# Transposing part of the attention probabilities on TensorE instead of by DMA

### What is the reference?

```python
# n = 2048 tokens, 8 heads of 64, windows of 512; each window sees itself and the one before it
bq = q.reshape(b, h, w, WINDOW, d) * QK_SCALE
bk, bv = (look_around(bk), look_around(bv))      # 512 -> 1024 keys (none before window 0)
sim = jnp.einsum('bhwid,bhwjd->bhwij', bq, bk)
mask = (i < j) | (i > j + WINDOW) | (j == -1)
attn = jax.nn.softmax(jnp.where(mask, -big, sim), axis=-1)
out = jnp.einsum('bhwij,bhwjd->bhwid', attn, bv)
x = x + out.reshape(b, n, INNER) @ wo
# then: layernorm, w1, gelu gate, w2
```

### What does the change do?

From step 16 on (windows 1 to 3 of both layers, 96 steps in all), the DMA transpose takes only the first six of the ten blocks. The last four (all of them of the second head) are transposed by TensorE: four products of a 128x128 block of PB with the identity into one bank of the pair 6 and 7, planned 2.12 steps after the step's own scores. ScalarE copies the 512 columns to PT (planned at 2.5 steps). The bank goes through the same ring as AV, wo and fill. AV waits for the copies too, and the exponentials that overwrite a PB wait for the products that read it. `by_pe` returns only head 1, so that VectorE's branch of the copy is never taken. The diff, cut to its core:

```diff
@@ plan_attention
+        for i in range(64):
+            for u in self.by_pe(l, i):
+                pe.append((i + 2.12 + 0.01 * u, "pt", (i, u)))
...
+            elif kind == "pt":
+                key, end = ("pt", g), tm + 0.9
+                self.npt[g[1]][l, g[0]] = len(self.npt[g[1]])
+                (act if g[1] else dve).append((g[0] + 2.5, "pt_ev", g))
...
+    def by_pe(self, l, i):
+        return [1] if i >= 16 else []
+
+    def wait_pt(self, e, name, l, i):
+        for u in range(2):
+            n = sum(key <= (l, i) for key in self.npt[u])
+            if n:
+                e.wait_ge(self.S(f"{name}{u}"), n)
@@ wait_ring
+        elif kind == "pt":
+            e.wait_ge(self.S(f"pt_ev{g[1]}"), self.npt[g[1]][l, g[0]] + 1)
@@ pe_att, AV
+                self.wait_pt(e, "pt_ev", l, 4 * n + 3)
@@ pe_att
+            elif what == "pt":
+                i, u = g
+                e.wait_ge(S("a_norm"), 64 * l + i + 1)
+                self.wait_ring(e, l, self.before[l][("pt", g)])
+                bank = P[:, self.bank[l][("pt", g)], :]
+                for j in range(4):
+                    b = 768 * u + 128 * j
+                    m = e.matmul(bank[:, j * 128:(j + 1) * 128],
+                                 self.PB[i % 3][:, b:b + 128], ident,
+                                 start=(j == 0), stop=(j == 3))
+                m.then_inc(S(f"pt_mm{u}"), 1)
@@
+    def evict_pt(self, l, i, u):
+        b = (i % 4) * 10 + 6 * u
+        return (self.PT[(i // 4) % 2][:, b:b + 4, :].rearrange("p a b -> p (a b)"),
+                self.P[:, self.bank[l][("pt", (i, u))], :])
@@ act_att, exp
                     e.wait_ge(S(f"tp{i % 3}"), 16 * (self.tpc(l, i) - 1))
+                    self.wait_pt(e, "pt_mm", *((l, i - 3) if i >= 3 else (l - 1, 63)))
@@ act_att
+            elif what == "pt_ev":
+                i, u = g
+                e.wait_ge(S(f"pt_mm{u}"), self.npt[u][l, i] + 1)
+                e.wait_ge(S("a_o"), 16 * l + i // 4 - 1)
+                dst, src = self.evict_pt(l, i, u)
+                e.activation(dst, src, AF.Identity).then_inc(S(f"pt_ev{u}"), 1)
@@ sp_att
-                e.dma_start_transpose(out=self.PT[n % 2][:, it * 10:it * 10 + nb, :],
-                                      in_=self.PB[i % 3][:, 0:nb * 128]
+                lo, hi = {0: (0, nb), 1: (0, 6), 2: (4, 6)}[len(self.by_pe(l, i))]
+                e.dma_start_transpose(out=self.PT[n % 2][:, it * 10 + lo:it * 10 + hi, :],
+                                      in_=self.PB[i % 3][:, lo * 128:hi * 128]
                                       ).then_inc(S(f"tp{i % 3}"), 16)
```

More of the change, by code:

```diff
@@ L144, in __init__ @@
         self.ring_last = {}
+        self.npt = [{}, {}]
         for l in range(2):
@@ L1186, in dve_att @@
                 m.then_inc(S("a_norm"), 1)
+            elif what == "pt_ev":
[3 more added lines that the diff above has]
+                dst, src = self.evict_pt(l, i, u)
+                e.tensor_copy(dst, src).then_inc(S(f"pt_ev{u}"), 1)
             elif what == "wo_add":
```

### Where does the old version spend its time?

One profiled execution on the slowest core, in us unless ns is written; L12 is line 12 of the kernel. 1 busy time (PEld: TensorE's weight loads), 2 busy tenths in 40 slices (PEclk: granted clock), 3 DMA queues, 4 the chain that ended last, 5 costly groups with the idle time before them and its releaser, 6 DMA issues.

```text
span 2269.5 us, 29209 instructions; the slowest of 8 cores (2255.3 to 2269.5 us)
## 1 busy us (share of the span) xinstructions
PE 2028.1 (89%) x9744; PEld 877.1 (39%) x9744; DVE 916.9 (40%) x1529; ACT 710.7 (31%) x1259; POOL 453.7 (20%) x739
## 2 busy tenths in 40 slices
PE   4999999999999887779999999995556799999998
PEld 1333444444443333234444444441222344444443
DVE  3413457922222476632222223445677432222334
ACT  2321124333333465532121211113554421212212
POOL 3312400010000022224110131100133341100453
PEclk9999999999999999889999999996677799999999
DMA  8643804573305698876741445553999748520464
GB/s 161 124 56 51 218 20 60 90 93 38 39 10 114 139 211 194 173 162 105 109 66 24 96 132 123 116 112 59 174 189 205 173 96 118 75 33 10 176 222 176
DMA packets 409833, 257.76 MB, mean 114 GB/s; under 512 B 291092, under 2 KB 369174, under 8 KB 409688
## 3 DMA queue, kind: packets, MB, share of 16 engines
q1 hardware_dynamic: 321864, 183.78, 34.1%
q0 software_dynamic: 87824, 72.12, 21.7%
HBM read 199.75 MB, written 50.34 MB: 110 GB/s over the span
## 4 chain that ended last, share of the span: by engine, by line
PE 74%; DMA 9%; issue 5%; DVE 4%; ACT 3%; POOL 2%; SPq 2%; DVEq 0%; ACTq 0%; POOLq 0%
PE P L1454 24%; PE P L1563 14%; PE P L950 10%; DMA PT<-PB 6%; PE P L660 5%; PE P L633 4%; PE P L1141 4%; PE P L1587 3%; PE P L845 2%; DMA NTT<-NB 2%; PE P L857 1%; ACT Y L1269 1%; ACT PB L1230 1%; DVE AM L1172 1%; SPq L1287 1%
## 5 line engine op out<-in xcount | busy, mean ns | idle before, releaser
L1454 PE MATMUL P<-NTT,W 128*128 128x512 bf16 x2752 | 600.3, 381 | 6.7 <-POOL NTT L1327 4.0
L1454 PEld LDWEIGHTS P<-NTT,W 128*128 128x128 bf16 x2752 | 269.6, 98 | 334.6 <-issue 14.0
L1563 PE MATMUL P<-W,PR 128*128 128x512 bf16 (+1 forms) x1408 | 318.1, 380 | 0.0
L1488 DVE SCALAR_TENSOR_TENSOR PR<-P,CF,GE 128x512 bf16<-128x512 f32 (+1 forms) x176 | 131.7, 750 | 449.4 <-ACT GE L1471 441.7
L1471 ACT ACTIVATE GE<-P,CF 128x512 bf16<-128x512 f32 x168 | 115.5, 689 | 446.1 <-PE P L1454 446.1
L1230 ACT ACTIVATE PB<-P,AM 128x640 bf16<-128x640 f32 (+4 forms) x256 | 183.9, 724 | 196.4 <-DVE ARZ L1180 101.2
L950 PE MATMUL P<-NTT,WH 128*128 128x512 bf16 x1024 | 221.2, 379 | 0.8 <-ACT V L877 0.8
L1172 DVE TENSOR_REDUCE AM<-P 128x2 f32<-128x1280 f32 (+4 forms) x128 | 168.9, 1320 | 130.5 <-PE P L1051 69.9
L1563 PEld LDWEIGHTS P<-W,PR 128*128 128x128 bf16 (+1 forms) x1408 | 133.3, 98 | 185.3 <-issue 38.4
L950 PEld LDWEIGHTS P<-NTT,WH 128*128 128x128 bf16 x1024 | 100.1, 98 | 121.9 <-issue 1.3
L1327 POOL TENSOR_SCALAR NTT<-NTT,CF 128x128 bf16<-128x128 bf16 x256 | 113.2, 455 | 164.3 <-DMA NTT<-Y 164.3
(11 more groups left out here) (161 smaller groups left out, 2157.3 us busy)
## 6 DMA issues: line engine op xcount, KB each, us to landing
W<-w1ag POOLq DMA_DIRECT2D x42, 512.0 KB, 8.0
X<-x SPq DMA_DIRECT2D x32, 512.0 KB, 6.2
XR<-XE SPq DMA_DIRECT2D x32, 512.0 KB, 3.5
XG<-XR SPq DMA_DIRECT2D x32, 512.0 KB, 4.6
W<-w2p POOLq DMA_DIRECT2D x22, 512.0 KB, 8.2
X<-x POOLq DMA_DIRECT2D x16, 512.0 KB, 4.6
WH<-whs POOLq DMA_DIRECT2D x16, 512.0 KB, 6.1
SD<-SO SPq DMA_DIRECT2D x32, 256.0 KB, 2.5
```

What stands on the lines that cost most here:

```text
L1454: i = e.matmul(self.P[:, p + j, :], self.W1[m % 7][:, k, j * 128:(j + 1) * 128], self.NTT[:, k, c * 512:(c + 1) * 512], start=(k == 0), st ...
L1488: e.scalar_tensor_tensor(self.PR[c][r, m, :], self.P[r, p, :], self.CF[r, col:col + 1], self.GE[n % 4][r, :], op0=ALU.add, op1=ALU.mult).t ...
L1563: i = e.matmul(self.P[:, b0 + hh, :], self.PR[t // 4][r, m, (t % 4) * 128:(t % 4 + 1) * 128], self.W2[m // 2][r, m % 2, hh * 512:(hh + 1) ...
```

### How long did it take before?

| what | us |
| --- | --- |
| time, median of 3 runs (2282.24 to 2302.26) | 2282.97 |
| the profiled execution's own time | 2271.03 |
| its span on the slowest core, core 3 | 2269.5 |
| spans of the 8 cores | 2255.3 to 2269.5 |
| PE busy in the span | 2028.1 (89%) |
| DVE busy | 916.9 (40%) |
| ACT busy | 710.7 (31%) |
| first and last AV product | 710.1 and 1801.6 |

### Faster or slower?

New time over old: 1.0061, so slower.

The changed kernel took 2297.03 us (median of 4) against 2282.83 us for the kernel before on the same chip (median of 4). The ratio is 1.0061, with a 95% interval of 1.0038 to 1.0084: some 14 us slower. The profiled executions took 2298.09 and 2271.03 us, so their spans differ by more than the medians do.

A forecast was written before the change was run, and what follows sets the result against it. The prediction took the DMA engines to bound layer 1, and PE to have next to nothing to spare in layer 0. Saving 34 us in layer 1 and 0 in layer 0 gave 2283 - 34 = 2249, predicted 2250 us, range 2222 to 2288.

The forecast's parts named there:

- I count 0: Layer 0, changed steps: products, ring waits and shorter transposes together were expected to change the time by 0 us.
- the ring of two banks: Layer 0: with one bank held by a fill, the ring adds waits; shorter transposes give about as much back.
- 34 us for layer 1: Layer 1, windows 1 to 3: 0.7 us saved in each of 48 steps, 34 us in all.
- 48 transposed blocks in four steps turned into 32: Layer 1, DMA: fewer blocks, Y's eight included; by that alone a step could fall from 4.26 to 2.8 us.
- a step of 3.55 us: Layer 1: expected step time after the change, against 4.26 us; PE was said to need 3.7 us at low clock.
- the DMA transposes bound layer 1: Layer 1, windows 1 to 3: the DMA engines set the time, at a share of 1.05 to 1.08.
- a way to the other side: Layer 0 loses to queues behind the copy and PE overrun, layer 1 yields only 15 us: 2297 us; no separate chance.
- about 1 us each for 36 groups: Layer 0, slower case: AV and wo queue behind the copy in the one free bank, for some 36 groups.
- 43 us of products: Layer 0, slower case: PE time of the added products, charged in full to this layer.
- TensorE's slack: Layer 0, slower case: PE's slack of 50 us, which waits and products together overrun by 29 us.
- the 15 us of that sum: Layer 1, slower case: the change yields only 15 us there, within the sum that gives 2297 us.
- Four products of 0.27 us, 1.1 us of PE a step: Layer 1: PE work added per step at the present clock, raising PE's need from 2.6 to 3.7 us.

### Why was the prediction wrong?

**The forecast.** It said 2250 us (2222 to 2288), a gain of 34 us in layer 1 and nothing in layer 0. Measured were 2297.03 us, 14 us slower than before: on core 3, 8 us were gained in layer 1 and 31 us lost in layer 0, in the 48 changed steps of each.

**The main cause.** TensorE's wait for ScalarE's copy of the transposed blocks lost the time, in layer 0. The products with the identity share PSUM banks 6 and 7 with AV, wo and fill, and in layer 0 a fill holds one of the two for most of the time. So the next of these in TensorE's list often gets the bank that the products have just filled (8 AVs and 13 wo products follow them directly), and has to wait until ScalarE has copied it to PT. TensorE waited 33.5 us for those copies in layer 0 and 4.9 us in layer 1, where no fills hold a bank. In a kernel with all products, but with copies that read PB and don't wait for the products, this wait alone made the difference between 2300.35 us and 2265.06 and 2273.67 us. In the median over the eight cores layer 0's changed steps took 211 us before, 215 us without the wait, 241 us with it, and 244 us in the changed kernel, whose copies also wait for the products. The wait reaches further than TensorE: the next scores stand behind it, and VectorE's wait for scores went from 41.4 to 80.2 us. It also came with a lower granted clock: the same 1169 TensorE instructions of layer 0's changed steps on core 3 kept it busy for 181.5 us at 0.86 in the changed kernel, and for 170.3 us at 0.92 without the waits. The Trainium skill's page "PSUM — Partial Sum Buffer", section "Engine vs sequencer instructions", says that ScalarE's queue is strictly first in, first out and that products start and complete in program order. The trace agrees: TensorE idled 2.85 us ahead of AV while fills and scores stood behind it, and the copy that it waited for stood behind two layernorm passes of ScalarE that waited 1.81 us for GpSimd.

**The step that failed first: "I count 0" for layer 0.** The prediction named the ring of two banks and let shorter transposes pay for it. They don't: with six blocks by DMA from step 24 on and nothing added, layer 0's changed steps fell by only 7 us (211 to 204 on core 3; 211 to 206 in the median over the cores), although the DMA share of the steps from 32 on fell from 0.89 to 0.79. What was added costs 38 us on that scale (204 to 242), most of it by TensorE's wait for the copy (26 us in the median over the cores). The prediction had set these waits equal to the relief, without a number for either.

**The second: 34 us for layer 1.** It came from 48 transposed blocks in four steps turned into 32, as if the DMA engines did nothing but transpose, and from a step of 3.55 us. The DMA engines also carry the residual, the buffer HB and weights. With the relief alone, the bytes moved in steps 32 to 63 of layer 1 fell by 16%, the DMA share only from 1.05 to 0.94, and a step took 3.9 us. The relief alone is worth 20 us in the whole kernel (2260.87 against 2281.2 us, in 40 of each layer's 48 changed steps). With all that was added layer 1 kept 8 us of the 34.

**What held, and what held for the wrong reason.** That the DMA transposes bound layer 1 was right in the main: ScalarE's wait for them fell from 43.5 to 26.4 us in the changed steps on core 3, and with the relief alone these steps fell from 189 to 179 us. The prediction also named a way to the other side, AV and wo queued behind the copy, at 2297 us. That was the way that the time went. That its sum meets the measured time is luck, for its parts were off: about 1 us each for 36 groups was 33.5 us over 23 waits; but it also charged 43 us of products to layer 0 and had them overrun TensorE's slack. In truth both layers together had 43 us of them, and they cost little: with three of the four left out the kernel took 2298.33 us, and with all four but no copies only 3.8 us more than without any. And layer 1 gained 8 us, not the 15 us of that sum.

**The products were priced too high.** "Four products of 0.27 us, 1.1 us of PE a step" multiplied a mean duration. The products overlap: a group of four took 0.38 us in the timeline, and 184 of them kept TensorE busy for 22.6 us in layer 1, 0.49 us a group, though each lasts 0.26 us. The page "VectorE: DVE Perf Modes" of the Trainium skill, in "The three transpose paths", has 390 ns for such a block by TensorE and 1309 ns by DMA, and its section "Rules for kernel authors" prefers TensorE where PSUM will do as the destination. In this trace a product lasted 0.22 to 0.26 us, shorter still, but the wait for the way out of PSUM decided: the measurement goes against the rule for layer 0 of this kernel.

**What stays open.** How the rest of TensorE's wait divides into the copy's length, the signals and its place in ScalarE's order. With the layernorm passes moved behind the copy, the waits ahead of AV fell from 17.9 to 8.2 us on core 3 and layer 0's changed steps got 11 us shorter in the median over the cores, but the kernel did not. A copy by VectorE, or another dealing of the banks, was not tried.

### What carries over to other kernels?

When work moves to TensorE, price the PSUM bank before the products: ask who takes the bank next in program order, and how long the evicting engine's queue is at that point. An item that follows directly on the one whose bank it takes pays the whole eviction, and everything behind it pays too. Count the relief of a shared engine against all that it carries in that stretch, and not against one kind of its work: here a third of the transposed blocks were 16% of the bytes, and a step got 7% shorter.

### What did the runs show of the hardware?

Short products back to back overlap far more than their durations say: 0.22 to 0.26 us each, but four in 0.38 us. ScalarE's copy of 512 columns took about as long from PSUM (0.595 us, f32 in) as from SBUF (0.627 us, bf16 in). While no bank waited for them, layer 0's changed steps took 215 us in the median over the cores with the copies (28.8 us, 0.6 us in each step), the products and the shorter transposes, 4 us more than in the kernel before, which had none of them. And idle time on TensorE came with a lower granted clock: 0.85 and 0.86 in the two kernels that waited for the copy in layer 0, 0.92 in the one that had the same instructions and no such wait.
